# An attention block on one core: x in eight pieces, reciprocals by pairs, the last head pair's chunks earlier, two batches written out per loop turn

## Chip, cores and metric

One Trainium2 chip, one NeuronCore of it. The metric is the device time of one execution, in microseconds (us), lower is better. An execution runs the whole kernel on all 16 images of the batch.

## What is computed

x has the shape 16 x 512 x 32 x 32. Each image goes through a group norm (32 groups), a 1x1 convolution to q, k and v, attention of 8 heads over the 1024 pixels, a 1x1 projection, and the residual sum:

```python
def _L0_conv_ref(x, gn_gamma, gn_beta, qkv_w, qkv_b, proj_w, proj_b):
    b, c, h, w = x.shape            # 16, 512, 32, 32
    hd = c // NUM_HEADS             # 64
    hw = h * w                      # 1024
    xn = group_norm(x, gn_gamma, gn_beta)
    qkv = jnp.einsum('oc,bchw->bohw', qkv_w, xn) + qkv_b[None, :, None, None]
    q, k, v = jnp.split(qkv, 3, axis=1)
    ...
    attn = jnp.einsum('bhdt,bhds->bhts', q, k) * (1.0 / np.sqrt(hd))
    attn = jax.nn.softmax(attn, axis=-1)
    h_attn = jnp.einsum('bhts,bhds->bhdt', attn, v).reshape(b, c, h, w)
    h_attn = jnp.einsum('oc,bchw->bohw', proj_w, h_attn) + proj_b[None, :, None, None]
    return x + h_attn
```

## The kernel before, in words

Every operand of a matmul is held as a high and a low part (float16 pairs; fp32r pairs for q and k), and a product is three matmul terms: high-high, high-low, low-high.

**Steps and turns.** A *step* is one head and one tile of 128 query rows: 128 x 1024 scores. A batch (one image) has 64 steps, numbered k; K = 64 b + k. The loops take two steps per *turn* (the two heads of one pair, same query tile), so a batch has 32 turns p = k/2. All engines run the same list of turns, tied by semaphores. Batch 0 and batch 15 are written out; batches 1 to 14 are a hardware loop on each engine (`Fori(1, B - 1)`, L529, L614, L718, L814, L976), so that each engine jumps back 13 times.

**One turn.** PE: scores of the next two steps (`pair_scores`, L887, 12 matmuls of 512 columns), half a unit of probabilities times values (`values`, L901, 24 matmuls of 256 columns; a unit is four steps), and one *chunk* (L859 or L871), which is a piece of q/k, of v or of the projection, into the one PSUM bank `mix`. VectorE (DVE): two row maxima from PSUM (`row_max`, L465), the scaled reciprocals of the row sums (`recip`, L470 and L473), the low parts of two normalised probability tiles (`low`, L477: prob times rcp minus the high part) and, every second turn, the low part of an output unit (`out_low`, L484). ScalarE (ACT): two exponentials with row sums (`exp`, L737), the high part of the even step (`high_even`, L743), every second turn `out_high` (L748), and the eviction of the chunk to the SBUF tile `fl` (L730). GpSimd (POOL): the high part of the odd step (`high_odd`, L683) and `split` of the last turn's chunk: a copy (L663, L670) and a two-input subtraction (L665, L672), or for a projection chunk one addition of the residual (L676). SyncE (SP): one transposing DMA of 0.5 MB per step (L579) that moves the probabilities of `ps` into `pt`, and the loads and stores.

**Order on DVE in a turn of before** (L497 to L513): row maxima of K+2 and K+3, reciprocal of K+2, low of K+1, out_low, low of K+2, reciprocal of K+3. Row k of `ps` and of the column tiles is k modulo 4; `scores` and `prob` are rings of three, so that exp of K+3 waits for the low of K (L736), and scores of K+2 wait for exp of K (L965). At the end of a batch the rings restart: step 63 takes slot 1, and scores of step 0 of the next batch wait for exp of step 63.

**Who waits for a transpose.** `staged_free` (L231) lets high_even and high_odd write row k modulo 4 of `ps` only after the transpose of step k-4 has landed. `unit_ready` (L926) lets PE begin a unit, in odd turns only, after its four transposes have landed: those of turns p-3 and p-2. SP in turn waits for PE (`s_pv`, L574) before it overwrites a half of `pt`.

**Slots.** The chunk of turn m is given by `slot` (L151): four q/k chunks of a head pair, then four others, over four windows of 8; the q/k chunks of pair 3 are slots 16 to 19, projections are slots 12 to 15 and 20 to 23, the next batch's first pair is 24 to 27.

**The norm of the next batch.** x of the next batch (2 MB) is loaded by one DMA at the start of a batch (L540). DVE takes statistics in turns 3 to 10 (L370), the channel means in turn 11 (L376 to L381), group sums go through PE, then DVE works out variance and inverse root with small instructions of 4 columns in turns 13 to 16 (L393 to L418). ACT normalises x in turns 17 to 20 (L804) and takes its high part in turns 20 to 23 (L811); POOL takes the low part in turns 20 to 23 (`x_low`, L652).

## Time and profile before

| | us |
|---|---|
| median of 3 runs | 3651.05 (3642.67 to 3652.39) |
| the profiled execution | 3644.42 |
| its span, first to last instruction | 3642.7 |

| engine | busy us | share of the span |
|---|---|---|
| PE | 3122.1 | 86% |
| DVE | 3210.1 | 88% |
| ACT | 2337.9 | 64% |
| POOL | 1607.0 | 44% |

The mean granted TensorE clock was 0.952. The span holds 512 turns of about 7 us between a setup of some 94 us and a last projection of some 50 us. Since all engines run turn by turn, the start of the first row maximum of a turn (L465) is a good mark for where a turn begins; the times below and in the next part are read against it. Instructions of an engine overlap by some 0.08 us at their ends, so the distance from start to start is a little less than a duration.

### The profile page before, as it was taken

Reading aid. Unit: us, or ns where it says so; the run is one execution under the profiler, and the core shown is the slowest. Engines: PE = TensorE matmul, PEld = TensorE weight load, DVE = VectorE, ACT = ScalarE, POOL = GpSimd, SP = SyncE. Lnnn points to the kernel's source line nnn. Section 1 sums busy time; section 2 is a strip of 40 time slices with the busy share of each in tenths; the row PEclk is TensorE's granted clock in tenths of the full one; section 3 lists DMA queues with packets and bytes.
Section 4 is the critical chain, followed back from the end, with each engine's and each line's share of the span. In section 5 each row is a group of like instructions: output and inputs, shape, how many; then the busy total and the mean of one; then the engine's idle time right before and its main releaser. Section 6 shows DMA issues by size and latency. Waiting matters only on the chain.

```text
span 3642.7 us, 78023 instructions
## 1 busy us (share of the span) xinstructions
PE 3122.1 (86%) x26216; PEld 1988.1 (55%) x26216; DVE 3210.1 (88%) x5073; ACT 2337.9 (64%) x3513; POOL 1607.0 (44%) x1483
## 2 busy tenths in 40 slices
PE   4879889888889888889888888888888888888996
PEld 2546555554555546555565555645555555554653
DVE  7998989989898898989989899898998989889994
ACT  4666666766667666666666667666676666766763
POOL 3444444544445444444444445444454444544442
PEclk9999999999999999999999999999999999999999
DMA  2999999999999999999999999999999999999997
GB/s 76 177 162 184 180 182 182 182 177 179 184 180 181 180 178 187 178 173 192 182 181 183 178 180 183 179 181 182 183 185 180 176 187 176 185 182 180 181 202 162
DMA packets 2180403, 648.53 MB, mean 178 GB/s; under 512 B 2136640, under 2 KB 2136640, under 8 KB 2179904
## 3 DMA queue, kind: packets, MB, share of 16 engines
q1 hardware_dynamic: 2179904, 642.41, 95.8%
q8 instruction: 248, 4.06, 0.5%
q14 instruction: 251, 2.06, 0.2%
HBM read 71.84 MB, written 33.55 MB: 29 GB/s over the span
## 4 chain that ended last, share of the span: by engine, by line
DVE 37%; issue 28%; SPq 9%; PE 9%; ACT 9%; DMA 4%; POOL 3%; POOLq 0%; DVEq 0%; ACTq 0%
DVE ps L477 15%; DVE small L465 11%; SPq L579 8%; ACT prob L737 5%; DMA pt<-ps 4%; PE mix L871 3%; PE scores L887 3%; ACT ps L743 3%; DVE part L470 2%; PE acc L901 2%; DVE rcp L473 2%; DVE on_lo L484 2%; DVE xstat L410 1%; POOL ps L683 1%; POOL xn_lo L652 1%
## 5 line engine op out<-in xcount | busy, mean ns | idle before, releaser
L737 ACT ACTIVATE prob<-scores,small 128x1024 f32<-128x1024 f32 x1024 | 1132.7, 1106 | 952.9 <-DVE small L465 946.7
L477 DVE SCALAR_TENSOR_TENSOR ps<-prob,rcp,ps 128x1024 f16<-128x1024 f32 x1024 | 1443.0, 1417 | 124.7 <-POOL ps L683 89.4
L465 DVE TENSOR_REDUCE small<-scores 128x1 f32<-128x1024 f32 x1024 | 1202.9, 1216 | 118.4 <-PE scores L887 86.5
L683 POOL TENSOR_SCALAR ps<-prob,rcp 128x1024 f16<-128x1024 f32 x512 | 572.1, 1117 | 1571.3 <-DVE rcp L473 1386.4
L901 PE MATMUL acc<-pt,v_hi 128*64 128x256 f16 x8192 | 775.3, 290 | 138.9 <-DMA pt<-ps 87.1
L743 ACT ACTIVATE ps<-prob,rcp 128x1024 f16<-128x1024 f32 x512 | 588.5, 1149 | 247.1 <-DVE rcp L473 155.8
L887 PE MATMUL scores<-k_hi,q_hi 64*128 64x512 f32 x2048 | 480.0, 465 | 256.5 <-ACT prob L737 220.5
L901 PEld LDWEIGHTS acc<-pt,v_hi 128*64 128x64 f16 x8192 | 457.9, 116 | 344.2 <-issue 294.8
L901 PE MATMUL acc<-pt,v_lo 128*64 128x256 f16 x4096 | 610.5, 287 | 0.0
L887 PEld LDWEIGHTS scores<-k_hi,q_hi 64*128 64x128 f32 x2048 | 201.2, 192 | 480.3 <-ACT prob L737 311.1
L887 PE MATMUL scores<-k_hi,q_lo 64*128 64x512 f32 x2048 | 427.1, 412 | 0.0
L887 PE MATMUL scores<-k_lo,q_hi 64*128 64x512 f32 x2048 | 425.8, 411 | 0.0
L730 ACT ACTIVATE fl<-mix,bias,inv 128x512 f32<-128x512 f32 x505 | 387.5, 767 | 39.8 <-PE mix L871 39.6
L871 PE MATMUL mix<-xn_hi,wt_hi 128*128 128x512 f16 x1016 | 272.5, 392 | 51.9 <-POOL xn_lo L652 33.2
L871 PE MATMUL mix<-xn_lo,wt_hi 128*128 128x512 f16 x1016 | 265.2, 384 | 0.0
L901 PEld LDWEIGHTS acc<-pt,v_lo 128*64 128x64 f16 x4096 | 262.4, 117 | 3.9
L871 PE MATMUL mix<-xn_hi,wt_lo 128*128 128x512 f16 x1016 | 261.8, 380 | 0.0
L676 POOL TENSOR_TENSOR hs<-fl,hs 128x512 f32<-128x512 f32 x128 | 185.7, 1451 | 157.9 <-DMA hs<-in_x 125.1
L652 POOL TENSOR_TENSOR xn_lo<-xs,xn_hi 128x1024 f16<-128x1024 f32 x64 | 149.7, 2340 | 195.4 <-ACT xn_hi L811 169.7
L887 PEld LDWEIGHTS scores<-k_hi,q_lo 64*128 64x128 f32 x2048 | 206.4, 197 | 49.2
L470 DVE TENSOR_SCALAR part<-sums 128x1 f32<-128x1 f32 x1024 | 153.0, 149 | 80.2 <-ACT prob L737 11.6
L887 PEld LDWEIGHTS scores<-k_lo,q_hi 64*128 64x128 f32 x2048 | 205.5, 197 | 24.4
(108 smaller groups left out, 3404.6 us busy)
## 6 DMA issues: line engine op xcount, KB each, us to landing
xs<-in_x SPq DMA_DIRECT2D x16, 2048.0 KB, 8.4
hs<-in_x SPq DMA_DIRECT2D x128, 256.0 KB, 3.6
out<-hs SPq DMA_DIRECT2D x128, 256.0 KB, 3.4
pt<-ps SPq DMA_TRANSPOSE x1024, 4.7
pt<-in_L_conv_qkv_w SPq DMA_DIRECT2D x12, 256.0 KB, 2.6
pt<-in_L_conv_proj_w SPq DMA_DIRECT2D x4, 256.0 KB, 2.6
pt<-in_L_conv_gn_gamma SPq DMA_DIRECT2D x1, 256.0 KB, 3.8
pt<-in_L_conv_gn_beta SPq DMA_DIRECT2D x1, 256.0 KB, 4.5
```

The lines of the kernel that those rows point to most:

```text
L465: dve.tensor_reduce(nmax[:, k % 4:k % 4 + 1], scores[:, k % RING, :], AX.X, ALU.max, negate=True).then_inc(s_max, 1)
L470: dve.tensor_scalar(part[:, k % 4:k % 4 + 1], sums[:, k % 4:k % 4 + 1], 1.0 / P_SCALE, None, ALU.mult).then_inc(s_part, 1)
L477: dve.scalar_tensor_tensor(out=ps[:, k % 4, 1, :], in0=prob[:, prob_slot(k), :], scalar=rcp[:, k % 4:k % 4 + 1], in1=ps[:, k % 4, 0, :], o ...
L579: sp.dma_start_transpose(out=dst, in_=ps[:, k % 4].rearrange("p l t -> p (l t)")).then_inc(s_pt[k % 4], 16)
L652: pool.tensor_tensor(xn_lo[:, c, :], xs[:, c, :], xn_hi[:, c, :], ALU.subtract).then_inc(s_xlo, 1)
L683: pool.tensor_scalar(ps[:, k % 4, 0, :], prob[:, prob_slot(k), :], rcp[:, k % 4:k % 4 + 1], 1.0, ALU.mult, ALU.mult).then_inc(s_ph_odd, 1)
L730: act.activation(flat, mix[:] if bank is None else bank, ACT.Identity, scale=inv[:, t:t + 1], bias=bias[:, t:t + 1]).then_inc(s_ev, 1)
L737: act.activation(prob[:, prob_slot(k), :], scores[:, k % RING, :], ACT.Exp, bias=nmax[:, k % 4:k % 4 + 1], scale=1.0, accum_out=sums[:, k ...
L743: act.activation(ps[:, k % 4, 0, :], prob[:, prob_slot(k), :], ACT.Copy, scale=rcp[:, k % 4:k % 4 + 1]).then_inc(s_ph_even, 1)
L871: mm = pe.matmul(bank, WTT[w][:, c, t * P:(t + 1) * P], rhs, start=(e == 0), stop=(e == 11))
L887: mm = pe.matmul(scores[:, (k + head) % STEPS % RING, cols], qq[rows, p % 2, tile_], kk[rows, p % 2, cols], start=(n == 0), stop=(n == len ...
L901: mm = pe.matmul(acc[head * HD:(head + 1) * HD, 0, :], v[:, s, d:d + HD], pt[:, u % 2, head, part, s, :], start=(s == 0 and n == 0), stop= ...
```

## The change

- x of a batch is loaded by eight DMAs of 256 KB, one per turn in turns 0 to 7, each between the two transposes of the turn; each piece has a semaphore of its own. The statistics move to turns 2 to 9, the means to turn 10, and the group sums and what follows to turns 11 to 14.
- `recips` treats the two columns of a turn in one L470 and one L473 instruction, at the head of the turn. The turn on DVE is now: reciprocals of K and K+1, row maxima of K+2 and K+3, low of K, out_low, low of K+1, then norm work. ACT's high_even(K) and POOL's high_odd(K+1) move to the head of the same turn; SP issues transpose K, then loads and stores, then transpose K+1.
- The q/k chunks of head pair 3 move from slots 16 to 19 to slots 14 to 17; projections are slots 12, 13 and 18 to 23.
- Normalising x moves from ACT to POOL (`x_apply`, turns 15 to 18); the high part on ACT moves to turns 18 to 21 and the low part on POOL to turns 19 to 22.
- The residual ring `hs` has three tiles instead of two; `ident` moves into scratch.
- The loops run over 7 turns of two batches each, written out one after the other.

```diff
-    NORM_AT = 13
+    NORM_AT = 11
+    HS = 3
...
+        SLOTS = ([(QK, 0, (1, j)) for j in range(4)] + [(V, 0, (1, j)) for j in range(4)] +
+                 [(QK, 0, (2, j)) for j in range(4)] + [(PROJ, -1, r) for r in (0, 1)] +
+                 [(QK, 0, (3, j)) for j in range(4)] + [(PROJ, -1, r) for r in range(2, 8)] +
+                 [(QK, 1, (0, j)) for j in range(4)] + [(V, 1, (0, j)) for j in range(4)])
...
                 def stats(self, part):
-                    if part == 0:
-                        dve.wait_ge(s_x_in, 16 * (self.b + 1))
+                    dve.wait_ge(s_x_in[part], 16 * (self.b + 1))
...
+            def recips(pair, k):
+                cols = slice(k % 4, k % 4 + 2)
+                dve.wait_ge(s_exp, 2 * pair + 2)
+                dve.tensor_scalar(part[:, cols], sums[:, cols], 1.0 / P_SCALE, None, ALU.mult).then_inc(s_part, 1)
+                dve.wait_ge(s_part, pair + 1)
+                dve.reciprocal(rcp[:, cols], part[:, cols]).then_inc(s_rcp, 1)
...
                 for k in range(0, STEPS, 2):
                     K, p = STEPS * b + k, k // 2
+                    pair = HALF_STEPS * b + p
+                    recips(pair, k)
                     if norm and p == NORM_AT:
                         norm.group_out()
-                    if more:
+                    if not (last and k >= STEPS - 2):
                         row_max(K + 2, (k + 2) % STEPS)
                         row_max(K + 3, (k + 3) % STEPS)
-                        recip(K + 2, (k + 2) % STEPS)
-                    low(K + 1, k + 1, HALF_STEPS * b + k // 2 + 1)
+                    dve.wait_ge(s_rcp, pair + 1)
+                    low(K, k, pair + 1)
                     if p % 2 == 0 and not (first and p < 4):
                         unit, u = unit_at(b, p - 1)
                         out_low(unit, parity(b if p >= 4 else b + 1), u)
-                    if more:
-                        dve.wait_ge(s_rcp, K + 3)
-                        low(K + 2, (k + 2) % STEPS, HALF_STEPS * b + k // 2 + 2)
-                        recip(K + 3, (k + 3) % STEPS)
+                    low(K + 1, k + 1, pair + 1)
                     if norm:
-                        if 3 <= p < 11:
-                            norm.stats(p - 3)
-                        if p == 11:
+                        if 2 <= p < 10:
+                            norm.stats(p - 2)
+                        if p == 10:
                             norm.channel_means()
...
-            with dve.Fori(1, B - 1) as b:
-                batch(b)
+            with dve.Fori(0, (B - 2) // 2) as i:
+                batch(2 * i + 1)
+                batch(2 * i + 2)
...
-                if not last:
-                    sp.wait_ge(s_xlo, CB * (b + 1))
-                    load_x(b + 1)
                 for k in range(0, STEPS, 2):
                     p = k // 2
-                    transposes(b, k + 1)
+                    transposes(b, k)
+                    if not last and p < 2 * CB:
+                        if p == 0:
+                            sp.wait_ge(s_xlo, CB * (b + 1))
+                            hold(sp)
+                        load_x(b + 1, p)
                     if not first:
-                        if p in (9, 18):
...
+                        if p == 9:
+                            for r in range(HS):
+                                load_residual(b - 1, r)
...
-                    if k + 2 < STEPS:
-                        transposes(b, k + 2)
+                    transposes(b, k + 1)
...
+            def x_apply(b, c):
+                if c == 0:
+                    pool.wait_ge(s_stat, STAT * (b + 1))
+                    hold(pool)
+                pool.tensor_scalar(xs[:, c, :], xs[:, c, :], a_x[:, c:c + 1], b_x[:, c:c + 1],
+                                   ALU.mult, ALU.add).then_inc(s_xap, 1)
...
-                    if not last and 20 <= p < 20 + CB:
-                        x_low(b + 1, p - 20)
+                    if not last and 15 <= p < 15 + CB:
+                        x_apply(b + 1, p - 15)
+                    if not last and 19 <= p < 19 + CB:
+                        x_low(b + 1, p - 19)
...
+                    high_even(b, k)
                     if more:
                         exp(K + 2, (k + 2) % STEPS, not (first and k == 0))
...
-                        high_even(b + (k + 2) // STEPS, (k + 2) % STEPS)
                         exp(K + 3, (k + 3) % STEPS)
```

## Rows read from the trace of the kernel before

**Rows 1.** The page: engines' busy time, the chain's shares, the exponential's group

```profile
PE 3122.1 (86%) x26216; PEld 1988.1 (55%) x26216; DVE 3210.1 (88%) x5073; ACT 2337.9 (64%) x3513; POOL 1607.0 (44%) x1483
...
DVE 37%; issue 28%; SPq 9%; PE 9%; ACT 9%; DMA 4%; POOL 3%; POOLq 0%; DVEq 0%; ACTq 0%
...
L737 ACT ACTIVATE prob<-scores,small 128x1024 f32<-128x1024 f32 x1024 | 1132.7, 1106 | 952.9 <-DVE small L465 946.7
```

**Rows 2.** Windows: stretch, its us, busy PE PEld DVE ACT POOL, clock, DMA, GB/s

```profile
94.20:301.80 207.60, 171.81 (x1470) 112.91 (x1470) 190.77 (x307) 138.75 (x206) 86.93 (x83) 0.93 0.96 171
...
1193.40:1415.00 221.60, 191.87 (x1636) 122.44 (x1634) 198.23 (x308) 144.55 (x216) 100.40 (x92) 0.96 0.99 182
...
3190.10:3407.10 217.00, 189.01 (x1636) 120.65 (x1633) 199.38 (x307) 144.15 (x216) 98.58 (x91) 0.98 0.99 183
```

**Rows 3.** Timeline of DVE, batch 5, turns 28 and 29 (start, duration)

```profile
1385.15 2.36 DVE L465 TENSOR_REDUCE small<-scores 128x1 f32<-128x1024 f32 x2
...
1387.92 1.61 DVE L477 SCALAR_TENSOR_TENSOR ps<-prob,rcp,ps 128x1024 f16<-128x1024 f32 x1
1389.46 0.41 DVE L484 SCALAR_TENSOR_TENSOR on_lo<-acc,on_hi 128x256 f16<-128x256 f32 x1
1389.79 1.27 DVE L477 SCALAR_TENSOR_TENSOR ps<-prob,rcp,ps 128x1024 f16<-128x1024 f32 x1
...
1391.26 2.35 DVE L465 TENSOR_REDUCE small<-scores 128x1 f32<-128x1024 f32 x2
...
1394.02 2.70 DVE L477 SCALAR_TENSOR_TENSOR ps<-prob,rcp,ps 128x1024 f16<-128x1024 f32 x2
...
1396.92 1.23 DVE L465 TENSOR_REDUCE small<-scores 128x1 f32<-128x1024 f32 x1
```

**Rows 4.** Timeline of PE, first score matmuls of two neighbouring turns

```profile
1382.56 0.50 PE L887 MATMUL scores<-k_hi,q_hi 64*128 64x512 f32 x2
...
1388.30 0.50 PE L887 MATMUL scores<-k_hi,q_hi 64*128 64x512 f32 x2
```

**Rows 5.** Timeline of POOL in the turns of rows 3

```profile
1385.42 1.12 POOL L683 TENSOR_SCALAR ps<-prob,rcp 128x1024 f16<-128x1024 f32 x1 [2.80 <-DVE rcp L473]
...
1387.18 1.26 POOL L665 TENSOR_TENSOR q_lo<-fl,q_hi 128x512 fp32r<-128x512 f32 x1
...
1393.29 1.16 POOL L672 TENSOR_TENSOR v_lo<-fl,v_hi 128x512 f16<-128x512 f32 x1
```

**Rows 6.** Timeline of DVE and POOL, batch 5, turn 21

```profile
1341.49 5.38 DVE L477 SCALAR_TENSOR_TENSOR ps<-prob,rcp,ps 128x1024 f16<-128x1024 f32 x2 [1.86 <-POOL ps L683]
...
1343.66 2.13 POOL L652 TENSOR_TENSOR xn_lo<-xs,xn_hi 128x1024 f16<-128x1024 f32 x1 [0.97 <-ACT xn_hi L811]
```

**Rows 7.** Lines L410 and L378: duration ns min/median/max, first and last start

```profile
L410 DVE TENSOR_SCALAR xstat<-xstat x48: 170/1020/1045, 22.2 to 3306.7; 128x4 f32<-128x4 f32 x48
...
L378 DVE TENSOR_TENSOR xstat<-xstat x16: 163/801/905, 19.5 to 3269.2; 128x4 f32<-128x4 f32 x16
```

**Rows 8.** Timeline, batch 5, turn 14: a small DVE instruction beside high_odd

```profile
1293.58 1.12 POOL L683 TENSOR_SCALAR ps<-prob,rcp 128x1024 f16<-128x1024 f32 x1 [6.19 <-DVE rcp L473]
...
1293.70 1.02 DVE L410 TENSOR_SCALAR xstat<-xstat 128x4 f32<-128x4 f32 x1
```

**Rows 9.** Timeline of DVE, batch 5: the norm's last work, turn 16

```profile
1308.77 0.16 DVE L406 TENSOR_TENSOR xstat<-xstat 128x4 f32<-128x4 f32 x1
...
1312.00 2.34 DVE L465 TENSOR_REDUCE small<-scores 128x1 f32<-128x1024 f32 x2
```

**Rows 10.** Timeline of PE, batch 5: turn 30, then over the loop's end

```profile
1402.54 0.50 PE L887 MATMUL scores<-k_hi,q_hi 64*128 64x512 f32 x2 [2.30 <-ACT prob L737]
...
1412.03 0.53 PE L887 MATMUL scores<-k_hi,q_hi 64*128 64x512 f32 x2 [3.68 <-issue]
```

**Rows 11.** SP's timeline behind the x load, and landing of transposes (us)

```profile
1199.38 7.50 SPq L579 DMA_TRANSPOSE pt<-ps  x1
...
pt<-ps SPq DMA_TRANSPOSE x1024, 4.7
```

More of the change, by code:

```diff
@@ L119, in attention_block @@
         s_rowb = sem("s_rowb")
-        s_x_in = sem("s_x_in")
+        s_x_in = [sem(f"s_x_in{i}") for i in range(8)]
         s_stat = sem("s_stat")
@@ L252, in out_place, with hs_count @@
             return on_part(par, u // 4, u % 4 * QT, QT)
+        HS_USES = [len(range(i, 8, HS)) for i in range(HS)]
+        def hs_count(b, r):
+            return HS_USES[r % HS] * b + r // HS + 1
         def unit_at(b, p):
@@ L488, in _ @@
             row_max(1, 1)
-            recip(0, 0)
-            dve.wait_ge(s_rcp, 1)
-            low(0, 0, 1)
-            recip(1, 1)
             def batch(b):
@@ L563, in _ @@
                 if n == 2:
-                    load_x(0)
+                    for i in range(2 * CB):
+                        load_x(0, i)
                 if n >= WRING:
@@ L607, in batch @@
                             store(b - 1, slot(b, p - 1)[2])
-                    if k + 2 < STEPS:
-                        transposes(b, k + 2)
-                    elif not last:
-                        transposes(b + 1, 0)
+                        if p == 27:
+                            for r in range(HS):
+                                sp.wait_ge(s_out[r], 16 * HS_USES[r] * b)
+                                hold(sp)
+                    transposes(b, k + 1)
             batch(0)
-            with sp.Fori(1, B - 1) as b:
-                batch(b)
+            with sp.Fori(0, (B - 2) // 2) as i:
+                batch(2 * i + 1)
+                batch(2 * i + 2)
             batch(B - 1)
@@ L618, in _ @@
                 if r == 0:
-                    for i in range(2):
-                        sp.wait_ge(s_out[i], 16 * 4 * (B - 1))
+                    for i in range(HS):
                         load_residual(B - 1, i)
@@ L623, in _ @@
                 store(B - 1, r)
-                if r < 6:
-                    sp.wait_ge(s_out[r % 2], 16 * (4 * (B - 1) + r // 2 + 1))
-                    load_residual(B - 1, r + 2)
-            for r in range(2):
-                sp.wait_ge(s_out[r], 16 * 4 * B)
+                if r + HS < 8:
+                    sp.wait_ge(s_out[r % HS], 16 * hs_count(B - 1, r))
+                    load_residual(B - 1, r + HS)
+            for r in range(HS):
+                sp.wait_ge(s_out[r], 16 * HS_USES[r] * B)
         @block.gpsimd
@@ L689, in _ @@
                 split(0, kind, what, c, pre_fl[c], None, c, c - 4, 0)
-            high_odd(0, 1)
             def batch(b):
@@ L696, in batch @@
                     p = k // 2
+                    high_odd(b, k + 1)
                     if p == 0 and not first:
@@ L708, in batch @@
                         else:
-                            split(b, kind, what, number(b, m), fl[:, m % 2, :], hs[:, what % 2, :], 0, 0, b - 1)
-                    if not last and 20 <= p < 20 + CB:
-                        x_low(b + 1, p - 20)
-                    if k + 3 < STEPS:
-                        high_odd(b, k + 3)
-                    elif not last:
-                        high_odd(b + 1, k + 3 - STEPS)
+                            split(b, kind, what, number(b, m), fl[:, m % 2, :], hs[:, what % HS, :], 0, 0, b - 1)
+                    if not last and 15 <= p < 15 + CB:
+                        x_apply(b + 1, p - 15)
+                    if not last and 19 <= p < 19 + CB:
+                        x_low(b + 1, p - 19)
             batch(0)
-            with pool.Fori(1, B - 1) as b:
-                batch(b)
+            with pool.Fori(0, (B - 2) // 2) as i:
+                batch(2 * i + 1)
+                batch(2 * i + 2)
             batch(B - 1)
             for r in range(8):
-                split(B - 1, PROJ, r, NCH * (B - 1) + 24 + r, fl[:, r % 2, :], hs[:, r % 2, :], 0, 0, B - 1)
+                split(B - 1, PROJ, r, NCH * (B - 1) + 24 + r, fl[:, r % 2, :], hs[:, r % HS, :], 0, 0, B - 1)
         @block.scalar
@@ L799, in batch @@
                         evacuate(c, fl[:, p % 2, :], kind, what)
[L800 to L801 removed]
+                    if not last and 18 <= p < 18 + CB:
+                        c = p - 18
                         if c == 0:
[L803 to L809 removed]
+                            act.wait_ge(s_chunk, number(b, LAST_QK[3]) + 1)
                         act.wait_ge(s_xap, CB * (b + 1) + c + 1)
@@ L813, in _ @@
             batch(0)
-            with act.Fori(1, B - 1) as b:
-                batch(b)
+            with act.Fori(0, (B - 2) // 2) as i:
+                batch(2 * i + 1)
+                batch(2 * i + 2)
             batch(B - 1)
@@ L975, in _ @@
             batch(0)
-            with pe.Fori(1, B - 1) as b:
-                batch(b)
+            with pe.Fori(0, (B - 2) // 2) as i:
+                batch(2 * i + 1)
+                batch(2 * i + 2)
             batch(B - 1)
```

72 lines of the change are left out of this document (22 added, 50 removed).

## The prediction

> **What bounds the kernel now.** The page comes first: DVE 88% and PE 86% busy, ACT and POOL far below, and a chain of waits of which DVE holds 37% and "issue" 28% [rows 1]. No engine is saturated, so the order of work inside a turn has to be read. Windows cut at the turn-0 row maxima of batches 0, 5 and 14 give 207.6, 221.6 and 217.0 us [rows 2]; the 14 loop batches together run from 301.8 to 3407.1, 3105.3 us. Batch 14, which leaves the loop instead of jumping back, is 4.6 shorter than batch 5: PE stands 3.68 us in "issue" at the jump and then restarts at the lower clock level, 1.2 GHz (its six score pairs last 2.66 us there, 1.66 otherwise) [rows 10]. So a jump costs about 4.6, and a loop batch without it (3105.3 - 13 x 4.6) / 14 = 217.5 us, or 6.80 per turn.
>
> An ordinary pair of turns is 6.11 and 5.66 long on DVE [rows 3]; PE needs 5.74 from scores to scores [rows 4]. Thus the two engines are nearly level in ordinary turns and 217.5 - 32 x 5.88 = 29 us per batch is excess: the x load, the norm, the low part of x, the batch's end.
>
> The most useful rows are those of DVE beside POOL. The low (L477) takes 1.27 us alone, but 1.61 in turn 28: it starts at 1387.92 while POOL's subtraction runs to 1388.44, and ends 1.09 later [rows 3, 5]. The same at 1341.49: two lows take 5.38 together, ending 1.08 after POOL's x_low ends at 1345.79 [rows 6]. Read as a rule of this trace: a low that meets a two-input POOL instruction doesn't run beside it, it runs after it. The norm's small instructions behave so too, even beside one-input work: L410 has a minimum of 0.17 but a median of 1.02, since it lies beside high_odd [rows 7, 8].
>
> **The turn after the change.** Set t = 0 at the first row maximum. The two maxima let the next instruction start at 2.27 (2.36 less an overlap of 0.08). A low is 1.27 with the next start at 1.20; out_low adds 0.34, and the two small instructions 0.28 up to the next row maximum, as the rows of turns 28 and 29 show by their distances [rows 3]. POOL's high_odd begins at 0.27 and, on a q/k chunk, its subtraction ends at 1387.18 + 1.26 - 1385.15 = 3.29; on a v chunk at 3.19 [rows 3, 5]. In the old turn the low starts at 2.77, behind a reciprocal; now it starts at 2.27 and waits for POOL all the same: it ends at 3.29 + 1.09 = 4.38. The second low ends at 5.57 (odd turn) or 5.90 (even). The exponential of K+3 may start only when the low of K is done; with 1.10 to 1.12 us, its readout of 0.19 and the hand-over that is 1.33, so that the reciprocals start at 5.71 at the earliest. Turn: 6.00 odd, 6.11 even. With v chunks 5.89 and 6.00. With a projection chunk POOL adds from 1.36 to 2.63, the low of K ends at 3.72, and DVE would need 5.33 to 5.44. So the saved pair of small instructions (0.32 per turn in L470 and L473) is mostly eaten by the collision that now lies whole on the path: ordinary turns stay at about 6.0. That is my least pleasant finding, and I price the halved reciprocals at nothing where there is a q/k chunk.
>
> **PE and the transposes.** The second low of a turn is now the last of its unit. It ends at 5.6, its transpose is issued behind the first one at about 6.9, lands 4.7 later [rows 11] at 11.6; PE then does values 1.5, chunk 2.75, scores 1.65, and the third turn's maxima can start at 17.6: a floor of 5.87 per turn. I use it where DVE needs less (turns 23 and 24). Everything else of PE fits under 6.0. SP's moved queue entries: an x piece between the two transposes delays the second by about 0.4 of issue and as much again of transfer, 17.6 + 1.1 in turns that are 6.4 or more long on DVE (3 x 6.4 = 19.2), so nothing; cover gone, 0.3 per turn. The three residual loads in turn 9 and the loads and stores in 13 to 15 and 19 to 24 stand in longer turns too: nothing, with the same price.
>
> **Stage by stage, one loop batch.** Turns 0 and 1: 6.00 each. Statistics (0.67, spacing 0.59) now follow the second low: an odd turn has 0.2 of waiting to fill, so 6.37 and 6.27 (q/k, v) odd, 6.70 and 6.60 even. Turns 2 to 9: 6.70, 6.37, 6.70, 6.27, 6.60, 6.27, 6.60, 6.37 = 51.9. The 7.5 us that one transpose spent behind the whole x [rows 11], with turns 2 and 3 of 9.6 and 7.3 us (row maxima of batch 5 at 1205.31, 1214.86, 1222.09), goes.
>
> The norm's small work stood right after reciprocals, when high_odd starts. A Newton step with what follows took 3.2 us from 1308.77 to 1312.00 [rows 9]; the whole norm added 1.95 + 2.8 + 1.55 + 1.55 + 3.2 = 11.1 per batch. Now it stands behind the second low, at 5.5 and later, when POOL has been idle since 3.3. Each instruction then costs about 0.20 (its minimum 0.16 to 0.17 and the wait for its own predecessor [rows 7]): means 1.17, variance 0.95, Newton 0.80 three times, factors 0.45. New is a wait: group sums on PE can start only when the means are done, one turn boundary before group_out instead of two turns, so DVE waits about 0.5 in turn 11 with its row maxima queued behind. Turns 10 to 14: 7.28, 7.25, 6.91, 5.92, 6.70 = 34.1.
>
> Turns 15 to 18: x_apply on POOL is a pairing that no row shows against a low. Low bound 0 (high_odd never meets a low in this trace). High bound: x_apply (as high_odd, 1.12) cannot start before the low of K ends, ends at 5.35, the second low at 6.44, turn 6.64. L378, a two-input DVE instruction, is held beside high_odd (median 801 ns, minimum 163 [rows 7]), nearest to a low; I take 6.64, 26.6 in all, against 24.2 at the low bound. The Trainium skill (SBUF — State Buffer, section "SBUF: two separate sides") says that the port pair shared by DVE and GpSimd is an exclusive lock, taken by a DVE instruction with two SBUF inputs and any GpSimd one that reads SBUF. By that rule x_apply costs what I took; read against the change, it is work moved from ACT, which never waits there, to the one engine that blocks DVE.
>
> Turns 19 to 22: x_low (2.13) waits for the low of K (3.72), ends at 5.70, the second low at 6.79, turn 6.99 each, 28.0 in all. Before, this stage held turns of 10.8 and 8.1 us (maxima at 1336.22, 1347.06, 1352.82, 1360.89). Turns 23, 24: 2 x 5.87. Turns 25 to 28: 24.2. Turn 29: 5.89. Turn 30: scores of the next batch wait for exp of step 63 [rows 10], which waits for the second low (5.80): 5.80 + 1.3 + 1.65 + 0.1 = 8.85. Turn 31: reciprocals and POOL ran ahead in that pause, so no collision: 6.33.
>
> Sum: 12.0 + 51.9 + 34.1 + 26.6 + 28.0 + 11.7 + 24.2 + 5.9 + 8.85 + 6.3 = 209.5 us against 217.5.
>
> **How the numbers follow.** Loop: 14 x 209.5 + 6 jumps x 4.6 = 2960.6, 144.7 less (112 from the batches, 32 from seven jumps). Batch 0, with no projection chunks: 204.3 against 207.6, 3.3 less. The last 30 turns (3407.1 to 3591.1, 184.0): 175.4, 8.6 less. Setup: the first statistics no longer wait for all of x, 1.8 less. The end is paced by PE and ACT in turn: nothing, and the third residual tile gives nothing there. Span 3642.7 - 158.4 = 3484.3; with 1.7 around it 3486.0. The profiled execution lies 6.6 below the median, so 3492.6.
>
> **Rivals.**
> 1. Forecast, order on DVE with collisions as computed: 3493, own range 3450 to 3530. Chance 0.46.
> 2. Transposes late: if x pieces, residuals and two transposes close together land 1.3 us later than 4.7 after issue, ordinary turns go to 6.3: 0.25 x 20 turns x 16 = 80, so 3570. For it: the 16-engine share is 0.99 in every batch [rows 2]; against it: transposes spread more evenly than before, when some waited for PE. Chance 0.18.
> 3. PE sets the pace at 5.74: if POOL's subtraction comes clear of the lows and x_apply doesn't hold them, each batch loses 6 more: 3395. Chance 0.18.
> 4. The loop doesn't give what it says: the jump costs twice as much with twice the body (new code to fetch behind it). 6 x 4.6 more: 3520. The Trainium skill (Runtime: NRT & Kernel Launch, "Instruction fetch mechanics") ties the stall to the jump's target lying outside the fetched pages, not to the body's length; rows show one body length only. Chance 0.10.
> 5. Slower than before: the last link of each unit is now the second low, and PE waits for its transpose in every odd turn. Decides when low-end to landing exceeds 3 x 6.8 - 5.6 - 5.9 = 8.9 us, against 6.0 reckoned here; one transpose took 7.5 us to issue behind x [rows 11]. At 10 us: 7.17 per turn, some 12 more per batch than before, 3800. Chance 0.08.
>
> The range 3405 to 3585 covers 1, 2, 4 and part of 3. What a measurement can tell from no change is about 0.3%: faster 0.89, same 0.03, slower 0.08.
>
> **What would show it.** Row maxima of ordinary q/k turns 6.0 to 6.1 apart (5.74: rival 3; 6.3: rival 2). Lows of even steps at 2.1 us, not 1.27. L410 at 0.17. The second low in turns 15 to 18 at about 2.1. Turns 2 and 3 below 6.8. Six pauses of 4.6 us, not seven or thirteen (9 us: rival 4). PE's waits for transposes in odd turns only, under 1 us. Wrong would make me: a clock level of 1.2 GHz outside the batch ends, because PE now pauses a little in each turn, or POOL's split starting at another time than 1.3 after the row maximum.

## The result, and the profile after

| | before | after |
|---|---|---|
| median of 4 runs | 3649.76 (3642.67 to 3652.39) | 3548.62 (3547.45 to 3549.21) |
| the profiled execution, its span | 3642.7 | 3546.7 |
| granted clock, mean | 0.952 | 0.967 |

The ratio is 0.9725 with a 95% interval of 0.9709 to 0.9742, a gain of 101 us. The forecast was 3493, a gain of 157; the time lies inside the range of 3405 to 3585. Code lines have moved: the row maximum is L472, the reciprocals L479 and L481, the low L485, out_low L492, `exp` L742, the transposes L585, the x pieces L544.

The page of the kernel after, to be read against [rows 1]: busy times, the chain, and the low's group.

```profile
PE 3068.1 (87%) x26216; PEld 1952.6 (55%) x26216; DVE 3255.7 (92%) x4049; ACT 2302.2 (65%) x3453; POOL 1902.0 (54%) x1543
...
DVE 32%; issue 27%; SPq 17%; PE 12%; DMA 7%; ACT 4%; DVEq 0%; ACTq 0%; POOL 0%; POOLq 0%
...
L485 DVE SCALAR_TENSOR_TENSOR ps<-prob,rcp,ps 128x1024 f16<-128x1024 f32 x1024 | 1685.6, 1666 | 11.4 <-POOL ps L683 6.1
```

DVE issues 1024 instructions fewer and is yet busy for 46 us more: the low takes 1666 ns in the mean (1417 before). The other sign is the chain: SP's issue, SPq, holds 17% where it held 9%. The profiled execution of the kernel after is as long as its median (3548.81 against 3548.62), where that of the kernel before was 5 us below the median.

Windows of batches 4, 5 and 14, to be read against [rows 2] (stretch, its us, busy PE PEld DVE ACT POOL, clock, DMA, GB/s). All engines jump back behind batch 4, not behind batches 5 and 14; some of the jump's cost falls into turn 0 of the batch that follows.

```profile
940.70:1155.90 215.20, 188.47 (x1636) 119.87 (x1634) 202.39 (x244) 142.44 (x213) 120.63 (x99) 0.98 1.04 188
1155.90:1370.50 214.60, 192.22 (x1636) 122.32 (x1636) 199.41 (x244) 142.18 (x213) 116.00 (x95) 0.96 1.01 185
3090.80:3305.20 214.40, 191.92 (x1636) 122.54 (x1636) 200.19 (x244) 142.80 (x213) 120.35 (x97) 0.96 1.02 189
```

Cut at the start of the first row maximum of each turn, the means over batches 1 to 14 are these (the forecast's jump share, 6 x 4.6 / 14 = 1.97, is put to turns 30 and 31):

| turns | before | forecast | after |
|---|---|---|---|
| 0, 1 | 11.87 | 12.0 | 12.19 |
| 2 to 9 | 54.35 | 51.9 | 53.27 |
| 10 to 14 | 35.13 | 34.1 | 33.76 |
| 15 to 18 | 29.33 | 26.6 | 26.71 |
| 19 to 22 | 28.36 | 28.0 | 27.99 |
| 23, 24 | 14.86 | 11.7 | 12.54 |
| 25 to 28 | 23.94 | 24.2 | 25.14 |
| 29 | 5.67 | 5.9 | 5.82 |
| 30, 31, jump | 18.30 | 17.1 | 17.37 |
| batch | 221.8 | 211.5 | 214.8 |

The gain sits where the excess was: turns 2 and 3 (16.9 to 14.0 us), turns 13 to 16 (33.0 to 25.8), turns 21 to 23 (24.6 to 20.2). Part of it is given back in turns 4 to 10 (43.7 to 46.5) and 17 to 20 (23.7 to 27.4).

The turn itself. DVE in turn 28 of batch 5, up to the row maxima of turn 29 (start, duration), which answers to [rows 3], then POOL in turn 28 ([rows 5]):

```profile
1342.15 0.17 DVE L479 TENSOR_SCALAR part<-sums 128x2 f32<-128x2 f32 x1
1342.35 0.17 DVE L481 RECIPROCAL rcp<-part 128x2 f32<-128x2 f32 x1
1342.45 2.36 DVE L472 TENSOR_REDUCE small<-scores 128x1 f32<-128x1024 f32 x2
1344.72 2.11 DVE L485 SCALAR_TENSOR_TENSOR ps<-prob,rcp,ps 128x1024 f16<-128x1024 f32 x1
1346.76 0.41 DVE L492 SCALAR_TENSOR_TENSOR on_lo<-acc,on_hi 128x256 f16<-128x256 f32 x1
1347.09 1.27 DVE L485 SCALAR_TENSOR_TENSOR ps<-prob,rcp,ps 128x1024 f16<-128x1024 f32 x1
...
1348.57 2.35 DVE L472 TENSOR_REDUCE small<-scores 128x1 f32<-128x1024 f32 x2
```

```profile
1342.73 1.12 POOL L683 TENSOR_SCALAR ps<-prob,rcp 128x1024 f16<-128x1024 f32 x1 [2.99 <-DVE rcp L481]
1343.79 0.61 POOL L664 CAST q_hi<-fl 128x512 fp32r<-128x512 f32 x1
1344.48 1.27 POOL L666 TENSOR_TENSOR q_lo<-fl,q_hi 128x512 fp32r<-128x512 f32 x1
```

The first low starts 2.27 after the row maximum and ends at 1346.83, 1.08 after POOL's subtraction ends at 1345.75: 4.38 after the row maximum, as forecast. The turn is 6.12 long (6.11 forecast; 6.19 in the mean of the 14 batches). Of the 1024 lows of the kernel after, 580 take longer than the 1.27 us of a low alone, and each of these ends 1.07 to 1.09 us after some POOL instruction ends.

x_apply beside lows (both lows of turn 18, batch 5, then POOL):

```profile
1279.00 2.10 DVE L485 SCALAR_TENSOR_TENSOR ps<-prob,rcp,ps 128x1024 f16<-128x1024 f32 x1
1281.37 1.88 DVE L485 SCALAR_TENSOR_TENSOR ps<-prob,rcp,ps 128x1024 f16<-128x1024 f32 x1
```

```profile
1280.02 2.16 POOL L690 TENSOR_SCALAR xs<-xs,xstat 128x1024 f32<-128x1024 f32 x1
```

x_apply starts before the first of these lows is over, ends at 1282.18, and the second low ends at 1283.25, 1.07 later. Of the two bounds, 24.2 and 26.6, it is the high one. The Trainium skill (SBUF — State Buffer, section "SBUF: two separate sides") calls the port pair shared by DVE and GpSimd an exclusive lock; by that rule x_apply and a low hold each other up, and the trace agrees, with 2.16 us for this x_apply and 1.88 against 1.27 for the low. All 60 x_apply of this kernel take 2.15 or more; the shortest one in the half-columns run below, with no low beside it, takes 1.18.

SP's timeline beside turns 5 and 6 of batch 5 (the x pieces of turns 4 to 6) shows what the forecast did not see, an x piece between each two pairs of transposes with hardly a gap:

```profile
1189.82 1.10 SPq L544 DMA_DIRECT2D xs<-in_x  x1
1191.18 5.44 SPq L585 DMA_TRANSPOSE pt<-ps  x2
1196.86 0.94 SPq L544 DMA_DIRECT2D xs<-in_x  x1
1198.05 5.49 SPq L585 DMA_TRANSPOSE pt<-ps  x2
1203.80 0.37 SPq L544 DMA_DIRECT2D xs<-in_x  x1
```

From piece to piece it takes 7.04 and 6.94 us, and SP idles for 0.5 of that. The waits tell who suffers; in us in total, times, longest. The kernel after, then the kernel before:

```profile
POOL ps L683 <- DMA pt<-ps: 573.1, 170, 6.5
...
PE acc L900 <- DMA pt<-ps: 264.4, 170, 6.6
```

```profile
POOL ps L683 <- DMA pt<-ps: 106.9, 16, 7.5
PE acc L901 <- DMA pt<-ps: 87.1, 50, 4.7
```

high_odd now waits 170 times for a landing that frees its row of `ps`, where it did so 16 times. The sum says how often a landing comes last, not how much time is lost: a wait that the landing ends was in part one for the reciprocals before. POOL's idle time ahead of high_odd as a whole fell, from 1571.3 to 1520.1 us. Its group in the kernel after, then before:

```profile
L683 POOL TENSOR_SCALAR ps<-prob,rcp 128x1024 f16<-128x1024 f32 x512 | 577.4, 1128 | 1520.1 <-DVE rcp L481 771.9
```

```profile
L683 POOL TENSOR_SCALAR ps<-prob,rcp 128x1024 f16<-128x1024 f32 x512 | 572.1, 1117 | 1571.3 <-DVE rcp L473 1386.4
```

How late it is can be read from the trace after, as means over batches 1 to 14. High_odd starts 0.21 us after the reciprocals end where nothing is late, 0.61 after them in turns 2 to 9 and 1.44 in turns 24 to 26. A late high_odd pushes POOL's subtraction back, and then the second low meets it: in turns 2 to 9 the second lows, counted from the end of the first, end 2.3 us per batch later than they would alone. PE is late too: its scores let the first row maximum start 0.8 us per batch later in these turns. In turns 23 to 28 the two are level, 1.9 and 1.8 us.

### The profile page after: what moved, and what is told of

The parts are those of the page before. It is cut to its first block, busy times and chain, and to the rows that moved or that the text cites. A ratio compares the mean times of both kernels' runs of the same rounds, so it can differ in the third digit from the quotient of the medians.

```text
span 3546.7 us, 77478 instructions
## 1 busy us (share of the span) xinstructions
PE 3068.1 (87%) x26216; PEld 1952.6 (55%) x26216; DVE 3255.7 (92%) x4049; ACT 2302.2 (65%) x3453; POOL 1902.0 (54%) x1543
## 4 chain that ended last, share of the span: by engine, by line
DVE 32%; issue 27%; SPq 17%; PE 12%; DMA 7%; ACT 4%; DVEq 0%; ACTq 0%; POOL 0%; POOLq 0%
DVE ps L485 20%; SPq L585 14%; DMA pt<-ps 7%; DVE small L472 5%; PE mix L870 5%; PE acc L900 3%; PE scores L886 3%; DVE part L479 2%; ACT ps L748 2%; DVE on_lo L492 2%; SPq L544 1%; ACT prob L742 1%; SPq L556 1%; PE mix L858 1%; DVE xstat L377 1%
## 5 line engine op out<-in xcount | busy, mean ns | idle before, releaser
L742 ACT ACTIVATE prob<-scores,small 128x1024 f32<-128x1024 f32 x1024 | 1140.7, 1114 | 882.1 <-DVE ps L485 776.5
L485 DVE SCALAR_TENSOR_TENSOR ps<-prob,rcp,ps 128x1024 f16<-128x1024 f32 x1024 | 1685.6, 1666 | 11.4 <-POOL ps L683 6.1
L683 POOL TENSOR_SCALAR ps<-prob,rcp 128x1024 f16<-128x1024 f32 x512 | 577.4, 1128 | 1520.1 <-DVE rcp L481 771.9
L472 DVE TENSOR_REDUCE small<-scores 128x1 f32<-128x1024 f32 x1024 | 1205.4, 1219 | 126.6 <-PE scores L886 125.5
L900 PE MATMUL acc<-pt,v_hi 128*64 128x256 f16 x8192 | 752.9, 285 | 273.9 <-DMA pt<-ps 264.4
L886 PE MATMUL scores<-k_hi,q_hi 64*128 64x512 f32 x2048 | 467.1, 453 | 124.7 <-ACT prob L742 115.0
L886 PE MATMUL scores<-k_hi,q_lo 64*128 64x512 f32 x2048 | 411.8, 398 | 0.0
L886 PE MATMUL scores<-k_lo,q_hi 64*128 64x512 f32 x2048 | 411.6, 398 | 0.0
L886 PEld LDWEIGHTS scores<-k_hi,q_lo 64*128 64x128 f32 x2048 | 197.7, 189 | 46.9
L666 POOL TENSOR_TENSOR k_lo<-fl,k_hi 128x512 fp32r<-128x512 f32 x126 | 206.4, 1638 | 10.7
L653 POOL TENSOR_TENSOR xn_lo<-xs,xn_hi 128x1024 f16<-128x1024 f32 x64 | 193.4, 3021 | 23.6 <-DVE xn_hi L443 23.6
L742 ACT ACTIVATION_READ_ACCUMULATOR prob<-scores,small 128x1 f32 x1024 | 197.0, 192 | 0.0
```

The lines of the kernel that those rows point to most:

```text
L472: dve.tensor_reduce(nmax[:, k % 4:k % 4 + 1], scores[:, k % RING, :], AX.X, ALU.max, negate=True).then_inc(s_max, 1)
L485: dve.scalar_tensor_tensor(out=ps[:, k % 4, 1, :], in0=prob[:, prob_slot(k), :], scalar=rcp[:, k % 4:k % 4 + 1], in1=ps[:, k % 4, 0, :], o ...
L653: pool.tensor_tensor(xn_lo[:, c, :], xs[:, c, :], xn_hi[:, c, :], ALU.subtract).then_inc(s_xlo, 1)
L666: pool.tensor_tensor(rest, flat, top.bitcast(F32), ALU.subtract).then_inc(s_split, 1)
L683: pool.tensor_scalar(ps[:, k % 4, 0, :], prob[:, prob_slot(k), :], rcp[:, k % 4:k % 4 + 1], 1.0, ALU.mult, ALU.mult).then_inc(s_ph_odd, 1)
L742: act.activation(prob[:, prob_slot(k), :], scores[:, k % RING, :], ACT.Exp, bias=nmax[:, k % 4:k % 4 + 1], scale=1.0, accum_out=sums[:, k ...
```

## The experiments

Each kernel is the changed one with the edit named, unless the text says otherwise. Times are medians; the kernel before gave 3651.9, 3651.1 or 3646.5 in the same sets of runs. Two theories run through them: that the order on DVE, with POOL's holds, sets the turn, and that SP's queue and the landings do.

**The loop over one batch**, on all five engines; the cut shows DVE's.

```diff
-            with dve.Fori(0, (B - 2) // 2) as i:
-                batch(2 * i + 1)
-                batch(2 * i + 2)
+            with dve.Fori(1, B - 1) as b:
+                batch(b)
```

> The changed kernel (3548.6) with loops over one batch per turn again: 13 jumps back in place of 6, nothing else. Theory A (a jump costs a fixed stall, 4.6 us by the trace of before, 3 by the longer turns 30 and 31 of the changed kernel): 21 to 32 us more, 3570 to 3581. Rival (the stall grows with the length of the body, so that half as many jumps over twice the body cost the same): within 5 us of 3548.6.

3578.84 us, ratio 0.9805 (0.9777 to 0.9833). 30.2 us more for seven more jumps is 4.3 each; by the spans (3572.0 and 3546.7) it is 3.6. Turns 31 and 0 hold it: 8.69 + 7.06 against 7.64 + 6.26. Inside the changed kernel, batches that jump are 3.9 longer in turns 30, 31 and 0 than those that don't. If the stall doubled with the body, 13 short jumps would cost about as much as 6 long ones, and the two kernels would lie within one stall; they lie 25 to 30 us apart, so rival 4 falls. The Trainium skill (Runtime: NRT & Kernel Launch, "Instruction fetch mechanics") ties the stall to the jump's target, and this run agrees as far as it goes, with 3.6 to 4.3 us per jump saved at twice the body; no run moves the target alone.

**x_apply back on ACT.**

```diff
-                    if not last and 15 <= p < 15 + CB:
-                        x_apply(b + 1, p - 15)
...
+                        act.activation(xs[:, c, :], xs[:, c, :], ACT.Identity, scale=a_x[:, c:c + 1],
+                                       bias=b_x[:, c:c + 1]).then_inc(s_xap, 1)
```

> The changed kernel with x normalised on ScalarE in turns 15 to 18 in place of GpSimd. Theory A (the second low waits for whatever GpSimd runs): turns 15 to 18 go from 6.65 and 6.73 to 6.0 and 6.1, 2.4 us per batch, 36 us in all: 3513. Rival B (the landing of the transposes sets the pace, the collision only fills the time): the turns go to 6.3 or stay, 0 to 20 us less: 3530 to 3550.

3558.77, ratio 0.9742 (0.9718 to 0.9766): no gain. Turns 15 to 18 fell from 26.7 to 25.6, but turns 19 to 24 rose from 40.5 to 42.7. Its chain and its wait:

```profile
DVE 25%; SPq 23%; issue 20%; PE 16%; DMA 9%; ACT 5%; DVEq 0%; ACTq 0%; POOL 0%; POOLq 0%
```

```profile
POOL ps L683 <- DMA pt<-ps: 718.4, 219, 7.3
```

DVE needs less in its own turns and the kernel gets nothing for it; the waits for landings, 718 us in all, grew meanwhile. So another bound stands close to DVE's, which the forecast had placed at 5.87 per turn and below.

**x in one load again, with the new turn.**

```diff
-                    if not last and p < 2 * CB:
-                        load_x(b + 1, p)
+                    if not last and p == 0:
+                        sp.dma_start(xs[:], xv[b + 1]).then_inc(s_x_in[0], 16)
```

> The changed kernel with x of a batch in one DMA of 2 MB again, between the two transposes of turn 0 (the first batch's x still in pieces). Theory A (the whole x holds one transpose up for 7 us, as it did before): turns 2 and 3 go to 9.5 and 7.3, about 3 to 5 us more per batch, 45 to 75 us in all: 3595 to 3625. Rival B (eight pieces between transposes cost as much as one block, spread thinly over turns 0 to 9): within 15 us of 3548.6.

3632.22, ratio 0.9949 (0.9930 to 0.9967), 84 more, and more than expected. Turns 2 and 3 are 11.23 and 8.41 (9.58 and 7.33 before the change). A transpose behind the whole x costs the new turn more than the old one, 19.6 us against 16.9 for the two turns. So in the new turn the pieces are worth 84 us, even though they have a price of their own.

**The reciprocals one by one.**

```diff
-                dve.tensor_scalar(part[:, cols], sums[:, cols], 1.0 / P_SCALE, None, ALU.mult).then_inc(s_part, 1)
-                dve.reciprocal(rcp[:, cols], part[:, cols]).then_inc(s_rcp, 1)
+                for i in range(2):
+                    col = slice(k % 4 + i, k % 4 + i + 1)
+                    dve.tensor_scalar(part[:, col], sums[:, col], ...)
+                    dve.reciprocal(rcp[:, col], part[:, col]).then_inc(s_rcp, 1)
```

> The changed kernel with the two sums of a turn inverted one after the other, in four small instructions in place of two. Theory A (DVE's order is on the path in ordinary turns): 0.33 us more in each of some 350 turns that DVE sets, 100 to 130 us in all: 3650 to 3680. Theory C or D (the queue of transposes sets the pace in most turns): 0 to 50 us more, 3550 to 3600.

3612.37, ratio 0.9898 (0.9878 to 0.9918): 64 us more, between the theories, 0.125 per turn for two more instructions and the waits between them. Its group of reciprocals and that of the changed kernel:

```profile
L482 DVE RECIPROCAL rcp<-part 128x1 f32<-128x1 f32 x1024 | 167.9, 164 | 35.4
```

```profile
L481 DVE RECIPROCAL rcp<-part 128x2 f32<-128x2 f32 x512 | 84.9, 166 | 20.9 <-DVE part L479 3.8
```

A reciprocal of two columns costs as much as one of a single column, 166 and 164 ns. In the new order the pair stands at the head of the turn, in front of everything, so a second one is not hidden.

**Plain transfers behind both transposes.**

```diff
                     transposes(b, k)
-                    (x piece, residual loads, stores)
                     transposes(b, k + 1)
+                    (x piece, residual loads, stores)
```

> The changed kernel with every load and store of a turn placed behind both transposes instead of between them. Theory C: the second transpose of a turn is no longer held up by 0.7 to 1.2 us of issue, but the queue's sum is the same: 0 to 20 us less, 3528 to 3549. Rival B' (only the landing of the second transpose counts, not the sum): turns with a piece fall to 6.3 to 6.4, turns 23 to 25 to 6.0: 50 us less, 3500.

3562.09, ratio 0.9758 (0.9738 to 0.9778), 13 more, which neither theory expected. Turn 23 falls to 5.34, but turn 25 is 9.81 (6.20 and 6.95 in the changed kernel): what stands behind the pair stands ahead of the next turn's transpose. Neither of the two places is free.

**Statistics ahead of the first low**, in the time in which that low waits for POOL.

```diff
+                    if norm and 2 <= p < 10:
+                        norm.stats(p - 2)
                     dve.wait_ge(s_rcp, pair + 1)
                     low(K, k, pair + 1)
...
-                        if 2 <= p < 10:
-                            norm.stats(p - 2)
```

> The changed kernel with each statistics instruction moved ahead of the low of K, into the time in which that low waits for GpSimd anyway. Theory A (collision on VectorE is the bound): turns 2 to 9 go from 6.3 to 6.7 down to 6.0 to 6.1, 0.5 us each, 58 us in all: 3490. Rival B (transposes set the pace; their floor with an x piece is about 6.2 to 6.4): 15 to 35 us less: 3515 to 3535.

3548.19, ratio 0.9714 (0.9690 to 0.9738): nothing, where DVE's order alone promised 3490. Turns 2 to 9 are 53.1, as before the edit. So DVE's order alone doesn't set these turns. The next two ask what does; both keep this edit.

**x pieces issued from ACT's queue.**

```diff
-                        load_x(b + 1, p)
...
+                        act.dma_start(xs[:, xc, xh * HALF:(xh + 1) * HALF],
+                                      xv[b + 1, :, xc, xh * HALF:(xh + 1) * HALF]).then_inc(s_x_in[p], 16)
```

> Statistics moved ahead of the low as in the run before, and the eight x pieces of a batch issued from ScalarE at the end of its turn in place of SP's queue. After the first four runs the collision is no longer the whole bound of turns 2 to 9. Theory C (SP's queue issues one thing after another, transpose, piece, transpose, 6.5 us a turn, and that order sets the pace): without the pieces in it turns 0 to 9 go to about 6.1, 4 us per batch, 60 us in all: 3490. Rival D (the DMA engines themselves are full, wherever a transfer is issued): within 10 us of 3548.

3524.57, ratio 0.9664 (0.9643 to 0.9685): 24 less than with the pieces on SP. Turns 2 to 9 fall from 53.1 to 50.0. From its timelines of SP and of ACT, then its chain:

```profile
1186.51 19.67 SPq L585 DMA_TRANSPOSE pt<-ps  x7
```

```profile
1192.66 0.34 ACTq L804 DMA_DIRECT2D xs<-in_x  x1
```

```profile
DVE 38%; issue 29%; PE 13%; DMA 7%; SPq 7%; ACT 4%; ACTq 1%; DVEq 1%; POOL 0%; POOLq 0%
```

The same bytes are moved at the same place of the turn; only the queue differs. SPq falls from 17% of the chain to 7%. Seven transposes in 19.67 are 2.81 each, 5.6 per turn, against the 7.0 with a piece between. The size was less than expected (24, not 60). It is also uncertain: 24 is the difference of the medians, while the spans of the profiled executions differ by 43 (3555.0 and 3512.4), since the one without this edit was the longest of its four and this one the shortest.

**No x load in batches 1 to 15**, the price of the piece with its bytes.

```diff
-                        load_x(b + 1, p)
```

> Statistics moved ahead of the low; x of batches 1 to 15 isn't loaded at all (the norm runs on what the tile holds, so those outputs are of the wrong input). It takes away issue and transfer together. Both C and D: turns 0 to 9 go to 6.0 to 6.1, 3480 to 3495. If neither holds and the collision alone is the bound: turns 2 to 9 stay at the 6.6 that they had, 3548.

3500.71, ratio 0.9588 (0.9566 to 0.9609). This kernel leaves out work that the result needs. Turns 2 to 9 are 6.12 in the mean. So in the profiled executions a piece on SP cost 0.52 per turn (6.64 to 6.12), of which 0.40 went with the queue (6.24) and 0.12 with the transfer itself. How it divides is less sure than the sum: by the medians both steps are 24 us (3548.2, 3524.6, 3500.7), 0.2 per turn each. The landings go the same way. From the end of the second low to the landing of its transpose it takes 7.6 us in turns 0 to 8 of the changed kernel, 6.5 with the pieces on ACT's queue and 6.0 here; high_odd starts 0.85 us after the reciprocals in turns 2 to 9 with the pieces on SP and the statistics ahead, 0.47 with the pieces on ACT's queue and 0.32 here.

**All plain transfers of the loop on ACT's queue**: x pieces, residual loads and stores, with the statistics ahead of the low.

```diff
-                            for r in range(HS):
-                                load_residual(b - 1, r)
...
+                            for r in range(HS):
+                                load_residual_a(b - 1, r)
...
```

> As the run with x pieces on ScalarE's queue (3524.6), and also the residual loads and the stores of turns 9 to 27 issued from ScalarE, so that SP's queue holds transposes alone. Theory C (SP's queue order sets the pace wherever a plain transfer stands in it): turns 10 to 12 and 23 to 25 lose 1.5 to 2.5 us per batch, 25 to 40 us in all: 3485 to 3500. Rival D (these stages are bound by the collisions and by DMA): within 8 us of 3524.6; or slower, where ScalarE's issue (0.4 to 1 us each) delays the next high part.

3491.41, ratio 0.9568 (0.9552 to 0.9584). This computes all of the reference and is faster than both kernels, than the changed one by 57 us. Its chain:

```profile
DVE 41%; issue 32%; PE 10%; DMA 7%; ACT 4%; SPq 2%; ACTq 2%; DVEq 1%; POOL 0%; POOLq 0%
```

Turns 23 and 24 are 5.35 and 5.47, but turn 25 is 7.88: turns 23 to 28 together win 0.9. By the spans of the profiled executions (3512.4 and 3502.7) the step from x alone to all plain transfers is 10 us, by the medians 33; 10 is the part that turn lengths explain (0.7 per batch). No run moves the transfers and leaves the statistics where they were, so the 57 us belong to both edits together.

**The same with x_apply on ACT.**

> As the run before it, with x normalised on ScalarE in turns 15 to 18. Theory A plus C (moving x off GpSimd brought nothing in the changed kernel only because SP's queue took over as the bound): with SP relieved, turns 15 to 18 keep 6.0 to 6.2 and the turns behind don't give it back: 20 to 35 us below the run before. Rival (PE's and the transposes' own floor of 5.9 to 6.2 binds there too): within 10 us of the run before.

3495.15, ratio 0.9589 (0.9573 to 0.9605): no gain that the runs can tell (3485 to 3499, against 3483 to 3505 without). Turns 15 to 18 are 24.75 instead of 26.65, near the low bound of the forecast's working (24.2); turns 11 and 19 to 25 give it back (8.70 instead of 7.95, 48.2 instead of 46.7). By the profiled executions the batch is 0.8 us shorter, but they are the shortest run of this kernel and the longest of the other. The 20 to 35 us of the theory did not come, even with SP's queue free of plain transfers.

**POOL's subtraction on half of its columns**, in batches 1 to 15, with x on ACT's queue. The kernel leaves half of each new low part of q, k and v out.

```diff
-                    pool.tensor_tensor(rest, flat, top.bitcast(F32), ALU.subtract).then_inc(s_split, 1)
+                    pool.tensor_tensor(rest[:, 0:n_], flat[:, 0:n_], top.bitcast(F32)[:, 0:n_], ALU.subtract)...
```

> As the run with x pieces on ScalarE's queue (3524.6), but GpSimd's subtraction of q, k and v chunks does only half of its columns in batches 1 to 15 (half of their low parts stay those of an older batch). Theory A (the low of K waits for that subtraction): low of K falls from 2.1 to about 1.5 us, q/k and v turns from 6.0 to 6.2 to the floor of 5.75 to 5.9 in turns 0 to 9 and 25 to 29; 35 to 70 us less: 3455 to 3490. Rival C (the queue of transposes is the bound, the low merely has time to wait): 0 to 15 us less.

3475.78, ratio 0.9537 (0.9521 to 0.9553): 49 less than without by the medians, 39 by the spans of the profiled executions (3512.4 and 3473.8). The low's group and the chain:

```profile
L485 DVE SCALAR_TENSOR_TENSOR ps<-prob,rcp,ps 128x1024 f16<-128x1024 f32 x1024 | 1510.7, 1494 | 14.1 <-POOL ps L680 9.0
```

```profile
SPq 26%; DVE 24%; issue 17%; PE 15%; DMA 10%; ACT 6%; ACTq 1%; DVEq 0%; POOL 0%; POOLq 0%
```

Ordinary turns (1, 26, 28, 29) fall to 5.72, 5.74, 5.80 and 5.69, from 5.97, 6.15, 6.19 and 5.82. The collision was on the path there, and with the subtraction halved SP's queue holds 26% of the chain (7% without): the next bound seems to lie 0.1 to 0.4 under DVE's turn.

**The norm's small instructions back behind the reciprocals.**

```diff
                     if norm and p == NORM_AT:
                         norm.group_out()
+                    if norm and p == NORM_AT + 1:
+                        norm.variance()
+                    if norm and NORM_AT + 1 < p <= NORM_AT + 4:
+                        norm.newton()
...
```

> The changed kernel with variance, Newton steps and factors moved from behind the second low to behind the reciprocals of the next turn, where high_odd runs beside them as in the kernel before. Theory A (small norm instructions wait for GpSimd; each L417 at 1.02 instead of 0.17): 5.3 us more per batch in turns 12 to 15, 60 to 80 us in all: 3610 to 3630. Rival (SP's queue or the transposes bind in this stage, so the extra DVE time is covered): under 25 us more.

3614.97, ratio 0.9913 (0.9896 to 0.9929): 66 more, as expected. Turns 12 to 15 are 7.96, 7.84, 8.52 and 5.17 against 6.42, 5.95, 6.55 and 6.74. The line's durations (ns min/median/max), the changed kernel and then this one:

```profile
L417 DVE TENSOR_SCALAR xstat<-xstat x48: 169/170/171, 20.2 to 3188.5; 128x4 f32<-128x4 f32 x48
```

```profile
L417 DVE TENSOR_SCALAR xstat<-xstat x48: 169/1024/1217, 20.1 to 3260.3; 128x4 f32<-128x4 f32 x48
```

This instruction of four columns costs 0.17 us behind the second low and 1.02 in the median where high_odd runs beside it. The place of the norm's small work is worth 66 us.

## Why the prediction was right, and where it was off

**The order on DVE: right.** Turn 28 is 6.12 in batch 5 and 6.19 in the mean (6.11), turn 29 is 5.82 (5.89), turns 19 to 22 are 6.99 (6.99) and turns 15 to 18 6.68 in the mean (6.64). The low of K takes 2.1 in turns 15 and 28, as marked, but less in the others (1.3 to 2.05), where it starts later or POOL ends sooner; L417 takes 0.17. The rule read from [rows 3, 5, 6] is too narrow: it holds behind any POOL instruction, not only behind one with two inputs. The half-columns run shows that the hold is on the path.

**The norm and the x load: right.** Turns 10 to 14 took 33.8 (34.1), and turns 2 and 3 lost 2.9 us of their excess (3.8 forecast); turn 3 took 7.2 where the mark was under 6.8. The one-load run prices the pieces at 84 us, the early-norm run the norm's new place at 66.

**The jump: right in kind, a little high.** Six jumps, 3.6 to 4.3 each, not 4.6, nor 9. The 4.6 was read from batch 5 alone; the 13 batches of before that jump are 5.2 longer than batch 14 in the mean.

**The step that failed: "SP's moved queue entries: nothing".** The prediction reckoned the piece's delay, found 17.6 + 1.1 inside three turns of 6.4, and took it for covered. It reckoned the landing 6.0 us after the second low ends, and 0.8 more with a piece (1.1 in its sum); measured are 7.6 in turns 0 to 8, and 6.0 where no x is loaded, so a piece delays it by some 1.6. And it reckoned only with PE's wait for the transposes. The other user of a landing, `staged_free` for high_odd, was not in the sum; the landing was the last thing it waited for 170 times instead of 16, and in turns 2 to 9 its lateness costs more than PE's (2.3 and 0.8 us per batch). Turns 2 to 9 took 53.3 (51.9), turns 23 and 24 12.5 (11.7, two turns of 5.87), turns 25 to 28 25.1 (24.2). These are 3.1 of the 3.3 us per batch that were missed, which make 46 us over 14 batches; the other groups nearly cancel. Taking the piece off SP's queue gave 24 us back, and all plain transfers, with the statistics moved, 57. The price named if cover is gone, 0.3 per turn, was near in size: the queue's part of a piece is 0.2 to 0.4.

**Also mis-sized.** The halved reciprocals were priced at nothing where a q/k chunk stands; in the single-reciprocal run the pair is worth 64 us. This is no part of the miss, since the forecast's turns held one pair of these instructions and came out right; the sentence on them was wrong. The last 30 turns were to shrink by 8.6 and grew by 2.6. Of this 1.1 is an error of reading: 184.0 ended at the second row maximum of the last turn; to the first it is 182.8. The 175.4 (5.85 per turn) was too low: 185.4 was measured, 10 more. All experiments but one left that stretch at 181 to 190; with single reciprocals it was 192. No run was aimed at it, and it stays open which wait sets it. Turn 30 took 9.73 (8.85). Its scores came late, and half of them ran at the lower clock, 1.2 GHz (PE, batch 5):

```profile
1361.46 0.50 PE L886 MATMUL scores<-k_hi,q_hi 64*128 64x512 f32 x2 [3.69 <-ACT prob L742]
...
1362.27 0.59 PE L886 MATMUL scores<-k_hi,q_hi 64*128 64x512 f32 x2
1362.65 0.63 PE L886 MATMUL scores<-k_lo,q_hi 64*128 64x512 f32 x2
1363.08 0.63 PE L886 MATMUL scores<-k_hi,q_lo 64*128 64x512 f32 x2
```

After 3.69 us of waiting the last three of the six groups ran at 0.59 to 0.63, the first two behind the leading one at 0.39 to 0.40; the granted clock was 1.00 from 1361.4 to 1362.3 and 0.50 from there to 1363.7. Turn 31 was shorter in return: both turns with the jumps are 17.4 (17.1). What was missed in the span is 46 in the loop, 11 in the last 30 turns (8.6 + 2.6), 2 in batch 0 and 3.4 behind the last row maximum, less 0.6 in the setup: 62 us (3484.3 to 3546.7). The median missed by 56 only, and that is luck: the forecast added 6.6 us because the profiled execution of before was that far below its median, and after the change there was no such distance.

**The rivals.** Rival 2, transposes late, was right in kind at a part of its size: 56 us above the forecast where it had 77, through POOL's wait more than through PE's. The 16-engine share did not tell it: it is 1.01 to 1.05 in batches 1 to 14 and 185 to 190 GB/s were moved, where 0.99 went with 182 and 183 before, so the share of before did not mark a limit. Rival 3 needed x_apply not to hold the low; it does. Rival 5 did not come: PE's waits for landings rose from 87 to 264 us, 1.6 us each in the mean, without making turns of 7.2 the rule. That mark of the prediction, under 1 us in odd turns, failed.

**What stays open.** Why removing a hold by x_apply gives nothing, while halving the subtraction gives 39 to 49: the runs show that the first wins in its own turns and loses about as much in the turns behind, not which wait takes it. How the miss divides between POOL's and PE's wait for a landing is read from starts and ends; no run frees one of them alone.

## What to carry to other kernels

Find every user of a transfer's landing before calling its delay covered: here the consumer was in the sum, and the engine that refills the source was the one that waited more. A plain load between or behind large transposing DMAs was not free here in any place tried; issued from an engine whose queue was otherwise empty it cost less. Where two bounds stand level, an edit that relieves one of them shows nothing, so look at what the chain names next before discarding it, and place short VectorE instructions where GpSimd is silent. Compare medians before building on turn lengths: a profiled execution can be the longest or the shortest of its kernel, and these lie up to 21 us apart here.

## What the runs showed of the hardware

- The low, a two-input VectorE instruction from SBUF, ends 1.07 to 1.09 us after whatever GpSimd instruction it meets, not only after two-input ones: of the 580 such cases after, 56 are behind a copy, 23 behind high_odd and 27 behind x_apply (a low alone takes 1.27). x_apply, itself a one-input instruction, takes 2.16 when it meets a low and 1.18 when it meets none (half-columns run).
- Issuing an x piece of 256 KB takes 0.36 to 1.24 us on the queue that carries the transposes (median 0.77) and 0.34 to 0.43 on ACT's (median 0.35), and from ACT's the kernel is 24 us faster.
- A transpose of 0.5 MB occupies its queue for 1.3 us at least, and for 2.7 to 2.8 in the rows where one follows the other.
- The jump of five engines costs 3.6 to 4.3 us, and not twice as much with a body of two batches.
